# Graph layers: tables from PSUM without GpSimd, edge counting unrolled, tile numbers loaded in fours

## What was changed

1. `gat_tables`: the bias enters the PSUM sum of the right projection by a matmul of three bf16 rows; the rest after the first bf16 part is made in PSUM by a matmul with minus the identity; ScalarE takes the first two parts out of PSUM and VectorE the third. VectorE adds z from PSUM. GpSimd has no work. The small linear columns are finished for all tiles at the end.
2. `gat_scores`: TensorE loads tile numbers 4 at a time instead of 32, two slots ahead of their use.
3. `count_edges`: the hardware loops are gone; the tables are read at fixed places, 8 and 4 values at a time on TensorE and 4 and 4 on ScalarE, some slots ahead.

In the diff, runs of more than three removed lines, which stand in the functions above, are left out as "...".

```diff
--- before.py
+++ after.py
@@ -698,22 +698,29 @@
 def gat_tables(nc, c, g, h, table):
-    U = 5
     with ExitStack() as ctx:
...
+        def sb(name, shape, dt=F32):
+            return ctx.enter_context(nc.sbuf_tensor(fresh(nc, name), shape, dt))
+        h_t = sb("h_t", [P, 2, P])
+        part = sb("self_part", [P, NODE_TILES, H])
+        linear = sb("linear", [P, NODE_TILES, SIDES])
+        sides = sb("own_sides", [P, NODE_TILES, SIDES])
+        xl = sb("xl_ring", [P, RING, XLW])
+        z = sb("z_own", [P, HC])
+        bias_parts = sb("bias_parts", [P, HC], BF16)
+        bias_part = sb("bias_part", [P, HC], BF16)
+        bias_left = sb("bias_left", [P, HC])
+        three = sb("three", [P, P], BF16)
+        minus = sb("minus", [P, P], BF16)
         ps = ctx.enter_context(nc.psum_tensor(fresh(nc, "tab_ps"), [P, 4, 2, BANK], F32))
         TURNED, LEFT, RIGHT, LINEAR = range(4)
-        with phase(nc, turned=0, h_t=0, proj=0, xl=0, xr=0, lin=0, z=0, parts=0, z_used=0, stored=RING, gap=0,
-                   h_stored=0, first=0, left=0, second=0, third=0) as (block, s):
+        with phase(nc, const=0, turned=0, h_t=0, proj=0, xl=0, lin=0, z=0, first=0, rest=0, second=0, third=0, scored=0,
+                   parts=0, stored=RING, h_stored=0) as (block, s):
             @block.tensor
@@ -722,8 +729,14 @@
                     nc.tensor.transpose(ps[:, TURNED, t % 2, 0:P], h[:, t, :], c.ident[:, :]).then_inc(s["turned"], 1)
+                def without_first(t):
+                    pe.wait_ge(s["z"], t + 1)
+                    pe.wait_ge(s["first"], t + 1)
+                    nc.tensor.matmul(ps[:, RIGHT, t % 2, :], minus[:, :], g.xr3[:, t, 0, 0:HC], start=False, stop=True,
+                                     skip_group_check=True).then_inc(s["rest"], 1)
                 turn(0)
                 for t in range(NODE_TILES):
                     if t + 1 < NODE_TILES:
                         turn(t + 1)
@@ -731,13 +744,22 @@
                     if t >= 2:
                         pe.wait_ge(s["xl"], t - 1)
-                        pe.wait_ge(s["xr"], t - 1)
+                        pe.wait_ge(s["third"], t - 1)
+                        pe.wait_ge(s["lin"], t - 1)
                     nc.tensor.matmul(ps[:, LEFT, t % 2, :], h_t[:, t % 2, :], g.w[0][:, 0:HC], start=True, stop=True)
-                    nc.tensor.matmul(ps[:, RIGHT, t % 2, :], h_t[:, t % 2, :], g.w[1][:, 0:HC], start=True, stop=True)
+                    nc.tensor.matmul(ps[:, RIGHT, t % 2, :], h_t[:, t % 2, :], g.w[1][:, 0:HC], start=True, stop=False,
+                                     skip_group_check=True)
+                    if t == 0:
+                        pe.wait_ge(s["const"], 1)
+                    nc.tensor.matmul(ps[:, RIGHT, t % 2, :], three[:, :], bias_parts[:, :], start=False, stop=False,
+                                     skip_group_check=True)
                     for k in range(2):
                         last = nc.tensor.matmul(ps[:, LINEAR, t % 2, k * H:(k + 1) * H], h_t[:, t % 2, :],
                                                 g.w[k][:, HC:XLW], start=True, stop=True)
                     last.then_inc(s["proj"], 1)
+                    if t > 0:
+                        without_first(t - 1)
+                without_first(NODE_TILES - 1)
             @block.scalar
             def _(act):
@@ -749,10 +771,9 @@
                     nc.scalar.copy(h_t[:, t % 2, :], ps[:, TURNED, t % 2, 0:P]).then_inc(s["h_t"], 1)
                 def second_part(t):
-                    act.wait_ge(s["left"], t + 1)
-                    nc.scalar.copy(g.xr3[:, t, 1, :], left[:, t % RING, :]).then_inc(s["second"], 1)
-                LAG = 2
+                    act.wait_ge(s["rest"], t + 1)
+                    nc.scalar.copy(g.xr3[:, t, 1, 0:HC], ps[:, RIGHT, t % 2, :]).then_inc(s["second"], 1)
                 take_turned(0)
                 for t in range(NODE_TILES):
                     if t + 1 < NODE_TILES:
@@ -763,78 +784,67 @@
                         act.wait_ge(s["stored"][t % RING], 16 * (t // RING))
                         act.wait_ge(s["z"], t - RING + 1)
                     nc.scalar.copy(xl[:, t % RING, 0:HC], ps[:, LEFT, t % 2, :]).then_inc(s["xl"], 1)
...
+                    if t > 0:
+                        second_part(t - 1)
+                    act.wait_ge(s["z"], t + 1)
+                    nc.scalar.copy(g.xr3[:, t, 0, 0:HC], ps[:, RIGHT, t % 2, :]).then_inc(s["first"], 1)
+                second_part(NODE_TILES - 1)
             @block.vector
             def _(dve):
-                def scores_of(t):
-                    dve.wait_ge(s["z"], t + 1)
-                    relu_scores(nc, g, c.rows[:, t % U, :], part[:, t, :]).then_inc(s["z_used"], 1)
+                link = linker(dve, s["parts"])
+                link(nc.vector.memset(bias_parts[:, :], 0.0))
+                link(nc.vector.memset(three[:, :], 0.0))
+                link(nc.vector.tensor_copy(bias_left[:, :], g.b_sum[:, 0:HC]))
+                for k in range(PARTS):
+                    row = slice(32 * k, 32 * k + 1)
+                    link(nc.vector.tensor_copy(bias_part[:, :], bias_left[:, :]))
+                    link(nc.vector.tensor_copy(bias_parts[row, :], bias_part[row, :]))
+                    link(nc.vector.memset(three[row, :], 1.0))
+                    if k + 1 < PARTS:
+                        link(nc.vector.tensor_tensor(out=bias_left[:, :], in0=bias_left[:, :], in1=bias_part[:, :],
+                                                     op=ALU.subtract))
+                nc.vector.tensor_scalar(minus[:, :], c.ident[:, :], -1.0, None, ALU.mult).then_inc(s["const"], 1)
                 def third_part(t):
                     dve.wait_ge(s["second"], t + 1)
...
+                    nc.vector.tensor_tensor(out=g.xr3[:, t, 2, 0:HC], in0=ps[:, RIGHT, t % 2, :],
+                                            in1=g.xr3[:, t, 1, 0:HC], op=ALU.subtract).then_inc(s["third"], 1)
                 for t in range(NODE_TILES):
                     dve.wait_ge(s["proj"], t + 1)
                     if t >= RING:
                         dve.wait_ge(s["stored"][t % RING], 16 * (t // RING))
...
+                    nc.vector.tensor_copy(xl[:, t % RING, HC:XLW], ps[:, LINEAR, t % 2, 0:H])
+                    nc.vector.tensor_copy(linear[:, t, :], ps[:, LINEAR, t % 2, 0:SIDES]).then_inc(s["lin"], 1)
+                    dve.wait_ge(s["xl"], t + 1)
+                    if t > 0:
+                        dve.wait_ge(s["scored"], t)
+                    nc.vector.tensor_tensor(out=z[:, :], in0=ps[:, RIGHT, t % 2, :], in1=xl[:, t % RING, 0:HC],
+                                            op=ALU.add).then_inc(s["z"], 1)
+                    if t > 0:
+                        third_part(t - 1)
+                    dve.wait_ge(s["z"], t + 1)
+                    relu_scores(nc, g, z, part[:, t, :]).then_inc(s["scored"], 1)
+                third_part(NODE_TILES - 1)
                 dve.wait_ge(s["lin"], NODE_TILES)
+                dve.wait_ge(s["scored"], NODE_TILES)
                 dve.wait_ge(s["third"], NODE_TILES)
-                link(nc.vector.tensor_tensor(out=own[:, :, :], in0=lin_l[:, :, :], in1=lin_r[:, :, :], op=ALU.add))
-                link(nc.vector.scalar_tensor_tensor(out=own[:, :, :], in0=part[:, :, :], scalar=1.0 - SLOPE,
-                                                    in1=own[:, :, :], op0=ALU.mult, op1=ALU.add))
+                link(nc.vector.tensor_tensor(out=sides[:, :, H:SIDES], in0=linear[:, :, H:SIDES],
+                                             in1=g.b_sum[:, HC:XLW].unsqueeze(1).to_broadcast([P, NODE_TILES, H]),
+                                             op=ALU.add))
+                link(nc.vector.tensor_tensor(out=sides[:, :, 0:H], in0=linear[:, :, 0:H], in1=sides[:, :, H:SIDES],
+                                             op=ALU.add))
+                link(nc.vector.scalar_tensor_tensor(out=sides[:, :, 0:H], in0=part[:, :, :], scalar=1.0 - SLOPE,
+                                                    in1=sides[:, :, 0:H], op0=ALU.mult, op1=ALU.add))
                 for k in range(PARTS):
-                    to = g.xr3[:, :, k, HC:XLW]
-                    link(nc.vector.tensor_copy(to, own[:, :, :]))
+                    to = g.xr3[:, :, k, HC:XRW]
+                    link(nc.vector.tensor_copy(to, sides[:, :, :]))
                     if k + 1 < PARTS:
-                        link(nc.vector.tensor_tensor(out=own[:, :, :], in0=own[:, :, :], in1=to, op=ALU.subtract))
+                        link(nc.vector.tensor_tensor(out=sides[:, :, :], in0=sides[:, :, :], in1=to,
+                                                     op=ALU.subtract))
             @block.sync
             def _(sp):
@@ -866,7 +876,7 @@
     Z = 6
     ROWS = 14
     HOTS = 3
-    LOAD = 32
+    LOAD = HALF
     GROUPS = SLOTS // GROUP
     HALVES = SLOTS // HALF
     with ExitStack() as ctx:
@@ -924,13 +934,19 @@
```

(118 more changed lines are left out.)

## The computation

```python
loop = jnp.arange(n)
src = jnp.concatenate([edge_index[0], loop])          # each node also has an edge to itself
dst = jnp.concatenate([edge_index[1], loop])
for i in range(2):
    xl = (x @ Wl[i] + bl[i]).reshape(n, 4, 128)
    xr = (x @ Wr[i] + br[i]).reshape(n, 4, 128)
    s = leaky_relu(xl[src] + xr[dst], 0.2)
    e = einsum('ehc,hc->eh', s, att[i])
    alpha = softmax of e over the edges of one dst
    out = segment_sum(alpha[:, :, None] * xl[src], dst)
    x = relu(layer_norm(out.mean(axis=1) + bias[i] + x))
```

## Where the time went without the edit

| what | us |
|---|---|
| median of 3 runs | 3486.74 |
| profiled execution: time / span | 3487.62 / 3485.7 |
| TensorE, VectorE, ScalarE, GpSimd busy | 2607.3, 2372.1, 1040.5, 945.2 |
| edge counting, 84.7 to 391.5 | 306.8 |
| a pair of slots in the count at half TensorE clock (ScalarE's copies L1762 at 155.33 and 156.00) | 0.67 |
| one score instruction (L985) in the scores, mean | 0.28 |
| one node tile of the tables (ScalarE's copies L765 at 799.64 and 804.00) | 4.36 |
| tables of the first pass, 756.7 to about 868 | 111 |
| tables of the second pass, to about 1985 | 113 |
| scores of the first pass, 868 to about 1385 | 517 |

### Its profile

One profiled execution on the slowest core, in us unless ns is written; L12 is line 12 of the kernel. 1 busy time (PEld: TensorE's weight loads), 2 busy tenths in 40 slices (PEclk: granted clock), 3 DMA queues, 4 the chain that ended last, 5 costly groups with the idle time before them and its releaser, 6 DMA issues. The chain is left out here.

```text
span 3485.7 us, 54518 instructions
## 1 busy us (share of the span) xinstructions
PE 2607.3 (75%) x12692; PEld 1581.9 (45%) x12798; DVE 2372.1 (68%) x10977; ACT 1040.5 (30%) x2293; POOL 945.2 (27%) x958
## 2 busy tenths in 40 slices
PE   3666389336899999439974699999924996698998
PEld 1444288113555555226662355555512665243444
DVE  4555566469899999854477899999984446333323
ACT  0556399013001001115532311000011553233332
POOL 0000000015777777200002577777710000000000
PEclk8888699667999999769996799999967998798999
DMA  0000050021999999235542299999904553500000
GB/s 23 0 0 0 13 238 1 16 55 58 319 331 331 332 324 330 86 66 152 149 83 64 81 341 335 330 325 330 331 30 91 149 150 61 235 0 7 13 19 19
DMA packets 396199, 507.05 MB, mean 145 GB/s; under 512 B 29059, under 2 KB 331908, under 8 KB 394532
## 3 DMA queue, kind: packets, MB, share of 16 engines
q1 hardware_dynamic: 329380, 229.61, 22.7%
q0 software_dynamic: 66560, 274.39, 21.6%
HBM read 409.28 MB, written 94.61 MB: 145 GB/s over the span
## 5 line engine op out<-in xcount | busy, mean ns | idle before, releaser
L897 POOL DMA_INDIRECT rows<-row_table,idx x832 | 791.4, 951 | 302.3 <-DVE rows L985 172.4
L942 PE MATMUL z_ps<-xr,hot_ta 128*128 x2398 | 662.4, 383 | 92.4 <-DVE rows L985 48.6
L953 PE MATMUL z_ps<-rows,ident 128*128 128x256 f32 x1664 | 569.3, 424 | 3.2 <-DMA rows<-row_table,idx 2.7
L1986 PE MATMUL dense_ps<-cnt,h 128*128 128x512 f32 (+1 forms) x1050 | 417.6, 556 | 87.0 <-ACT cnt L1944 83.3
L985 DVE SCALAR_TENSOR_TENSOR rows<-rows,att_all 128x128 f32<-128x128 f32 x1664 | 416.9, 286 | 3.5
L985 DVE SCALAR_TENSOR_TENSOR rows<-z_ps,att_all 128x128 f32<-128x128 f32 x1664 | 406.5, 280 | 0.0
L942 PEld LDWEIGHTS z_ps<-xr,hot_ta 128*128 128x128 bf16 x2496 | 243.5, 98 | 347.2 <-issue 187.4
L1280 PE MATMUL acc_m<-xr,hot_m 128*128 x1984 | 340.8, 294 | 73.3 <-DMA xr<-kept_rows 32.7
L1280 PEld LDWEIGHTS acc_m<-xr,hot_m 128*128 128x128 f32 x1984 | 268.9, 192 | 188.8 <-issue 185.9
L1011 DVE TENSOR_TENSOR rows<-z_ps,rows 128x256 f32<-128x256 f32 x832 | 346.3, 416 | 10.4 <-PE z_ps L953 10.4
L1944 DVE CAST cnt<-counts 128x512 f32<-128x512 uint16 (+1 forms) x261 | 103.0, 397 | 331.8 <-PE dense_ps L1986 308.8
(11 more groups left out here) (397 smaller groups left out, 3778.0 us busy)
## 6 DMA issues: line engine op xcount, KB each, us to landing
xr<-kept_rows SPq DMA_DIRECT2D x124, 512.0 KB, 4.1
kept_rows<-rows SPq DMA_DIRECT2D x416, 128.0 KB, 5.4
spread_a<-rel_rows SPq DMA_DIRECT2D x208, 128.0 KB, 5.3
counts_line<-counts SPq DMA_DIRECT2D x1, 19550.0 KB
counts<-counts_line SPq DMA_DIRECT2D x6, 3200.0 KB, 24.3
rows<-row_table,idx POOLq DMA_INDIRECT x832, 5.7
row_table<-xl_ring SPq DMA_DIRECT2D x50, 258.0 KB, 2.0
rows<-row_table SPq DMA_DIRECT2D x32, 320.0 KB
```

The source lines that it names most:

```text
L897: nc.gpsimd.indirect_dma_start(out=rows[:, u, :], out_offset=None, in_=table, in_offset=bass.IndirectOffsetOnAxis(ap=c.idx[:, n:n + 1], ax ...
L942: nc.tensor.matmul(ps[:, n % Z, :], hot, tile[:, m, 0:HC], start=m == 0, stop=False, skip_group_check=True)
L953: nc.tensor.matmul(ps[:, n % Z, HALF_C:HC], c.ident[:, :], rows[:, n % ROWS, HALF_C:HC], start=False, stop=True, skip_group_check=True).th ...
L1986: last = nc.tensor.matmul(ps[:, SUM, q % 2, 0:size * W_NODES], h[:, k, :], cnt[:, n % BUFS, 0:size * W_NODES], start=k == 0, stop=k == NOD ...
```

## Forecast, written ahead of the run

The edge count and the two table passes were taken to decide the time, with the scores bound by VectorE. 3487 - 83 (count) + 20 (tables) - 4 (scores) = 3420 us, between 3375 and 3470.

## Timing with the edit

Run time stayed within half a per cent, up by 0.25%.

The changed kernel takes 3496.26 us (median of 18 runs, 3491.09 to 3500.43) against 3487.27 us before (18 runs): ratio 1.0025, 95% interval 1.0017 to 1.0032. It is a little slower, where 3420 us was forecast. The profiled execution of the changed kernel has a span of 3493.0 us, 7.3 us more than before.

What follows compares the result with a forecast made beforehand.

Steps and rivals of the forecast that it cites:

- the edge count: Count of edges, 306.8 us before: at 0.57 us a pair of slots it takes 224 us, a gain of about 83 us.
- the two passes of the tables: Tables, about 110 us a pass before: +8 us a pass and +2 for the constants, +20 us in all.
- the scores: Scores of both layers, bound by VectorE: loads in fours remove only small TensorE holes, -4 us.
- the ring: Tables: projection, ScalarE copy, z addition, third part, next projection; 4.4 us a tile at full clock, over 6.5 at half.
- the mix of clocks seen before: Tables: with full and half clock mixed as in earlier traces, a node tile was expected to take 4.7 us.
- Removing GpSimd's work: Tables: VectorE's score instructions take 0.28 us instead of 1.34 beside GpSimd; VectorE needs some 2.5 us a tile.
- the cost of register loads and of half clock: Edge count: 0.10 us a pair of slots on top of ScalarE's 0.47 us for draining a pair.
- The other side: Register loads stall TensorE about 1 us each (count 340 us); scores' loads and half-clock tables add 50: 3560 us; slower 0.08.

## Looking back

### Why the prediction was wrong

The forecast was 3420 us, between 3375 and 3470, from a gain of 83 us in the edge count, a loss of 20 us in the two passes of the tables and a gain of 4 us in the scores.

**The main cause of the outcome.** The new tables tie their engines into one ring: TensorE projects a node tile, ScalarE copies the left half out of PSUM, VectorE adds z (the input of the self-edge scores) and makes the third bf16 part of the tile before, and only then may TensorE project again, because the right projection has two PSUM banks and the bank is free only when that third part is made. While the other engines work, TensorE waits 1.86 us a tile, and when it projects again its clock mostly falls to 1.2 GHz (half clock): of 23 tiles of the first pass 17 ran at 6.15 to 6.41 us, one of them with most of its projection at 1.2 GHz (0.50 of full clock from 745.3 to 748.5 us), and 6 at 4.7 us. In the kernel before the change a tile took 4.36 us. The longer tiles cost 36.3 and 37.9 us in the two passes and eats the 64.4 us won ahead of them. Three runs show it from three sides. With the old tables put back the kernel took 3422.89 us. With four banks for the right projection, so that the ring is open, it took 3346.36 us, at 2.62 us a tile with the same matmuls. With the ring left closed but TensorE's wait filled with seven useless matmuls a tile, it took 3434.52 us: the granted clock rose from 0.80 to 0.98, and each tile took 4.56 us. So of the 73 us that the new tables cost against the old ones, 62 went with the filled wait (3496.26 - 3434.52), nearly all of them by the half clock: some 7 of them, an estimate, are 46 tiles at 4.56 us where a full-clock tile took 4.71 before the filling. The closed ring without half clock costs only 12 (3434.52 - 3422.89).

**The step that failed: the mean tile at "the mix of clocks seen before".** The ring had been found before the run, and both of its times were nearly right: 4.4 us forecast at full clock and 4.71 measured, over 6.5 at half clock and 6.40 measured. The mean was put at 4.7 us, as if half clock touched one tile in seven. It was about 5.9 us: (6 x 4.72 + 17 x 6.35) / 23. Even by the mix before, a granted clock of 0.82 from 770 to 858 us or half clock for 36% of the time, it would have been, as an estimate, 4.4 + 0.36 x 2.1 = 5.2 us. And the granted clock of a stretch is an average over time: at 0.80 the half clock fills 40% of the time, but in that slow tile this time lay on the projection and the full-clock time mostly on the wait, where it is worth nothing. In the kernel before the half clock was just as common and cost nothing. Two windows of one tile's length each, in its tables:

```profile
core 0: us, PE busy (x) PEld busy (x) DVE busy (x) ACT busy (x) POOL busy (x), PEclk, DMA share, GB/s
804.36:808.72 4.36, 2.49 (x10) 1.34 (x10) 4.36 (x15) 1.80 (x5) 2.58 (x3) 1.00 0.17 64
...
813.08:817.44 4.36, 4.32 (x10) 2.06 (x11) 4.36 (x15) 1.80 (x5) 2.58 (x3) 0.60 0.16 62
```

TensorE's work grew from 2.49 to 4.32 us, which still fits, and VectorE, busy all of both, set the pace. The change took VectorE's work away and put TensorE on the path, so the same clock got a price. The tables lost 74 us where 20 were forecast: 54 of the 76 us between forecast and result. With the wait filled, and so without most of the half clock, the kernel's 3434.52 us lie inside the range given.

**Removing GpSimd's work: right, and without use.** The forecast said that VectorE's slow score instructions come from GpSimd working beside them. They fell from 1.34 to 0.28 us as forecast. Before, two of a tile's four were slow, 1.34 and 1.25 us, and each ended 0.15 us behind a GpSimd instruction (804.44 behind an addition that ended at 804.29, 805.62 behind a subtraction that ended at 805.47). In the Trainium skill, the page "GPSIMD Engine Reference", section "1. Specifications", says that GpSimd shares its SBUF interface with VectorE and that VectorE instructions with two SBUF inputs contend with it; both inputs of this one are in SBUF, and the trace agrees with 1.34 us beside GpSimd and 0.28 without. VectorE's relief could not be collected, since it stood in the ring: in the kernel with four banks, where the ring is open, a tile takes 2.62 us against the old 4.36, and that kernel is 76.5 us faster than the one with the old tables put back (3422.89 - 3346.36).

**The edge count: right in kind, 20 us too good.** The gain was 63.6 us at the end, not 83. The term was the cost of register loads and of half clock, put at 0.10 us a pair of slots on top of ScalarE's 0.47. A group of four pairs took 2.46 us, 0.61 a pair: where the program loads 8 and 4 register values TensorE stands idle 0.42 and 0.19 us, with no engine or transfer to wait for. These 0.61 us a group are 0.15 a pair. The half clock all but left the count (0.86 to 0.99), and was no longer a cost.

**The scores: nothing.** The forecast was 4 us less for both passes, from smaller register loads on TensorE. The stretch from the start of the first scores to the second tables took 1002.4 us and then 1001.8. In the 517 us of the scores themselves VectorE is busy 98% in both kernels, and the smaller loads neither help nor hurt.

**The other side, as it was told.** The way to a slower kernel named beforehand was a stall of a microsecond at each small register load. It did not happen: the holes at the loads were 0.42 and 0.19 us in the count, and the scores lost nothing. The second half of that way, tables at half clock, did.

**What the half clock follows.** With TensorE's wait filled its clock rose: busy 71.55 of 105.00 us went with 0.80, and 100.51 of 105.00 with 0.98. That more work lowers the clock is ruled out; whether the closed hole or the added work raised it is not separated. In the Trainium skill, the page "TensorE: Matmul & The Clock Gate", section "A second HAM failure mode: psum-queue depth-cycling", says that a TensorE that idles briefly between groups of matmuls while it cycles through PSUM banks swings between its two clocks and loses throughput by it. The traces here agree: 1.86 us of waiting in a tile, and a clock that goes from full to half and back within one tile. Why 17 tiles fell to half clock and 6 did not is not settled by any run.

### What to carry to other kernels

Before handing work back to TensorE, draw the ring that the buffers close: what has to happen between the start of one projection and the release of the bank for the next. If TensorE is on it and waits in it, price its matmuls at 1.2 GHz too: with waits of 1.86 us a tile 17 tiles of 23 ran so, with waits of 0.79 us (the wait for the third part moved behind the left projection) none after the start. The mean clock of the stretch before the change is no guide, because it was measured where VectorE set the pace. Then open the ring first (a bank more, or a wait moved behind the matmul that doesn't need it): here the moved wait alone (3397.20 us) made the change worth 89 us against the kernel before, and two more banks for the right projection, taken from the buffers beside it (3346.36 us), made it worth 140.

### What was not expected of the hardware

- More matmuls made the kernel faster. Seven extra bf16 matmuls of 512 columns a tile, 1.67 us of TensorE, took 62 us off the whole.
- The three kernels whose tables leave TensorE less idle were granted full clock from 710 us on, after the first two or three tiles: 1.00 with the left projection moved ahead (it still waits 0.79 us a tile), with four banks and with the filled wait. The changed kernel had 0.80 over the same stretch of its tables.
- TensorE was at half clock for part of the old count, and hardly at all in the new one: 0.86 with 211.45 us of 306.80 busy, and 0.99 once unrolled, with 183.18 of 243.00 busy. The largest hole in the rows had shrunk from 2.33 to 0.42 us; no run tells whether that is the reason.
- The profile's name for the end of a wait can be a neighbour's: 1.86 us put down to ScalarE's copy of the turned tile were a wait for VectorE's third part. With that wait moved behind the left projection, the right one started before the copy had ended (733.22 against 733.36 us).
